# Float32 last expert layers in the last two blocks, and another order of the last projections and sums in the second pass

**Profiler page.** The page is one execution under the profiler, slowest core; times in us unless marked ns, Lnnn a source line. Parts: engine busy times, 40 slices in busy tenths (PEclk is TensorE's granted clock), DMA queues, the critical chain, the costliest instruction groups (busy, mean ns, idle before and its releaser), DMA issues.

```text
span 1067.3 us, 19825 instructions
## 1 busy us (share of the span) xinstructions
PE 993.9 (93%) x5902; PEld 530.3 (50%) x5902; DVE 732.2 (69%) x1673; ACT 598.7 (56%) x925; POOL 254.5 (24%) x363
## 2 busy tenths in 40 slices
PE   4789999999887999999999999989999999999986
PEld 1334444444344646555555656554555555555553
DVE  4778788777446586868787886655755746646477
ACT  4565666665446364737374654422764845737467
POOL 0421222212111424353534434140001010010000
PEclk9989999999999999999999999999999999999989
DMA  9999999999699394949486674817476575574300
GB/s 369 415 417 378 402 387 391 392 393 386 259 402 404 115 335 170 359 169 364 172 311 224 247 286 147 308 67 236 154 232 202 177 250 167 199 248 152 129 11 11
DMA packets 75561, 278.54 MB, mean 261 GB/s; under 512 B 8448, under 2 KB 8448, under 8 KB 75136
## 3 DMA queue, kind: packets, MB, share of 16 engines
q1 hardware_dynamic: 74304, 270.57, 69.0%
q10 hardware_dynamic: 576, 5.38, 1.2%
q0 software_dynamic: 640, 2.10, 0.5%
HBM read 208.80 MB, written 69.21 MB: 260 GB/s over the span
## 4 chain that ended last, share of the span: by engine, by line
PE 59%; ACT 14%; issue 9%; DVE 8%; DMA 8%; POOL 1%; SPq 0%; DVEq 0%; ACTq 0%; POOLq 0%
PE acc_ps L393 31%; PE b_ps L393 24%; DMA ring<-adj_dram 8%; ACT wide L1063 3%; ACT union L1061 3%; DVE x L1540 3%; ACT union L1069 1%; PE tr_ps L393 1%; ACT wide L1071 1%; DVE union L1523 1%; DVE halves L330 1%; PE b_ps L593 1%; ACT L979 1%; DVE stats L1107 1%; ACT halves L322 1%
## 5 line engine op out<-in xcount | busy, mean ns | idle before, releaser
L393 PE MATMUL acc_ps<-ring,feat 128*128 128x512 f16 x768 | 183.0, 381 | 3.5 <-DVE feat L1326 2.6
L330 DVE TENSOR_TENSOR halves<-ring,halves 128x1024 f16<-128x1024 f32 x128 | 151.8, 1219 | 50.1 <-ACT halves L322 49.6
L322 ACT ACTIVATE halves<-ring 128x1024 f16<-128x1024 f32 x128 | 131.2, 1050 | 61.0 <-DMA ring<-adj_dram 35.2
L393 PEld LDWEIGHTS acc_ps<-ring,feat 128*128 128x128 f16 x768 | 73.8, 99 | 87.3 <-issue 14.7
L393 PE MATMUL acc_ps<-halves,feat 128*128 128x512 f16 x384 | 93.1, 395 | 23.5 <-DVE halves L330 15.2
L330 DVE TENSOR_TENSOR union<-ring,union 128x1024 f16<-128x1024 f32 x64 | 87.2, 1381 | 28.0 <-ACT union L322 27.9
L393 PE MATMUL acc_ps<-halves,sup 128*128 128x512 f16 x384 | 91.8, 383 | 5.6 <-DVE halves L330 2.9
L393 PE MATMUL acc_ps<-union,feat 128*128 128x512 f16 x384 | 88.4, 379 | 0.8 <-DVE union L330 0.8
L393 PE MATMUL acc_ps<-ring,sup 128*128 128x512 f16 x384 | 89.0, 379 | 0.0
L256 POOL TENSOR_TENSOR spare<-neg_half 128x1 f32<-128x1 f32 x72 | 41.8, 581 | 185.0 <-DVE deg L1218 123.1
L1604 POOL TENSOR_TENSOR rstd<-var,neg_half 128x4 f32<-128x4 f32 x24 | 31.8, 1327 | 203.9 <-DVE var L1115 203.9
(11 more groups left out here) (220 smaller groups left out, 1779.9 us busy)
## 6 DMA issues: line engine op xcount, KB each, us to landing
ring<-adj_dram SPq DMA_DIRECT2D x192, 512.0 KB, 6.8
ring<-saved_halves SPq DMA_DIRECT2D x192, 512.0 KB, 5.1
saved_halves<-halves SPq DMA_DIRECT2D x96, 512.0 KB, 6.5
saved_halves<-union SPq DMA_DIRECT2D x32, 512.0 KB, 6.5
side<-x_dram SPq DMA_DIRECT2D x4, 512.0 KB, 6.4
out_dram<-x POOLq DMA_DIRECT2D x8, 256.0 KB, 3.9
x<-x_dram ACTq DMA_DIRECT2D x1, 1792.0 KB, 14.6
par<-par_dram ACTq DMA_DIRECT2D x1, 1666.5 KB, 9.4
```

Source lines behind the costliest of these rows:

```text
L322: nc.scalar.activation(buffer(ph, q)[:, 0], ring[:, q % SLOTS], ACT.Copy).then_inc(hi_done, 1)
L330: dve.tensor_tensor(buffer(ph, q)[:, 1], ring[:, q % SLOTS], buffer(ph, q)[:, 0], ALU.subtract).then_inc(lo_done, 1)
L393: return nc.tensor.matmul(o, l, r, start=start, stop=stop, **k)
```

**Starting point.**

| | before |
|---|---|
| median of 3 runs | 1067.6 us (1065.77 to 1068.18) |
| profiled execution, its own time | 1069.34 us |
| profiled execution, span | 1067.3 us |
| TensorE busy (PE) | 993.9 us, 93% |
| VectorE busy (DVE) | 732.2 us, 69% |
| ScalarE busy (ACT) | 598.7 us, 56% |
| GpSimd busy (POOL) | 254.5 us, 24% |

**Reference program.**

```python
x = x + gnn0(layernorm(x), adj)      # normalized adjacency times (x W^T + b)
x = x + mamba2(layernorm(x))         # in-projection, 4-tap conv, SSD scan in chunks of 128, gated RMS norm, out-projection
x = x + gnn1(layernorm(x), x2, adj)  # adj @ x and adj @ x2, each through 3 relu layers, then merged
x = x + experts(layernorm(x))        # 8 experts of 3 layers, weighted by a softmax:
    h = relu(bn(einsum('bfd,edh->bfeh', x, W1) + b1))
    h = relu(bn(einsum('bfeh,ehk->bfek', h, W2) + b2))
    y = einsum('bfeh,ehd->bfed', h, Wo) + bo
    einsum('bfed,fe->bfd', y, w)     # w = softmax(x @ Wr + br), per row
```

**Patch.** In the last two blocks the second expert layer's result is kept once, in float32 (`h2_32`): ScalarE writes it in one activation, VectorE takes no difference, and the last layer is one float32 matmul a tile in place of three float16 ones. In the second pass the projections take turns in `tr_ps` and `b2`; that of tile 2 moves behind the last strips, except at the seam; the running sums move from `b5` to `b2`, so that the waits for `dec` and `dece` move from the decay exponents to the score matmul behind them. At the seam VectorE updates `x` and takes the sums of a tile before it normalizes the tile before.

```diff
+        h2_32 = [union[:, i, BT:] for i in range(3)]
...
 # chunk_scores
                 wait(pe, p1["ee"], n)
-                wait(pe, p1["dec"], a + 1)
-                wait(pe, p1["dece"], 2 * a + 2)
                 wait(pe, p1["rows"], 3 * a + 3)
...
                 wait(pe, p1["m"], n)
+                wait(pe, p1["dec"], a + 1)
+                wait(pe, p1["dece"], 2 * a + 2)
                 mm(b2[:, 0:P], bs[:, cc], cs[:, cc]).then_inc(p1["gt_ps"], 1)
...
-            def chunk_project(a, c):
+            def chunk_project(b, a, c):
                 n = C * a + c
                 wait(pe, p1["yT"], n + 1)
-                wait(pe, p1["x2"], n)
+                wait(pe, p1["x2"], n - 1)
+                if c % 2:
+                    wait(pe, p1["m"], C * b)
+                bk = (tr_ps, b2)[c % 2]
                 for k in range(2):
-                    ins = mm(tr_ps[:, 0:D], y_t[c % 2][:, k * P:(k + 1) * P], w_ol[:, k, :], start=(k == 0), stop=(k == 1))
+                    ins = mm(bk[:, 0:D], y_t[c % 2][:, k * P:(k + 1) * P], w_ol[:, k, :], start=(k == 0), stop=(k == 1))
...
-                norm_fill = 2 if isinstance(b, int) and b == 1 else 5
+                norm_fill = 3 if isinstance(b, int) and b == 1 else 5
...
                     wait(pe, p1["da"], b)
-                    mm(b5[:, CH:2 * CH], tri[:], da[:]).then_inc(p1["cums_ps"], 1)
+                    wait(pe, p1["xbc"], 3 * a + 2)
+                    mm(b2[:, CH:2 * CH], tri[:], da[:]).then_inc(p1["cums_ps"], 1)
...
-                    mm(b5[:, 2 * CH:3 * CH], pc("last"), acum).then_inc(p1["end_ps"], 1)
+                    mm(b2[:, 2 * CH:3 * CH], pc("last"), acum).then_inc(p1["end_ps"], 1)
...
                     chunk_turn(a, 3)
-                    chunk_project(a, 2)
+                    if seam:
+                        chunk_project(b, a, 2)
                 fill(14, G)
                 if before:
-                    chunk_project(a, 3)
+                    if not seam:
+                        chunk_project(b, a, 2)
+                    chunk_project(b, a, 3)
...
-            def expert_out(a, e):
+            def expert_out(a, e, exact):
                 n = E * a + e
-                wait(pe, p2["h2_lo"], n + 1)
                 wait(pe, p2["acc"], C * (n - 1))
                 bk = (b2, b7)[e % 2]
+                if exact:
+                    wait(pe, p2["h2"], n + 1)
+                    for c in range(C):
+                        ins = mm(bk[:, c * D:(c + 1) * D], h2_32[e % 3][:, c * P:(c + 1) * P], experts_stage[:, 2 * E + e, :])
+                    ins.then_inc(p2["wo_ps"], 1)
+                    return
+                wait(pe, p2["h2_lo"], n + 1)
...
 # ScalarE, iter1
-                wait(act, p1["rest"], b)
-                A(dece[:, 1:3].rearrange("p k n -> p (k n)"), b5[:, CH:3 * CH], ACT.Exp).then_inc(p1["dece"], 1)
+                wait(act, p1["end_ps"], b)
                 wait(act, p1["dec"], b)
+                A(dece[:, 1:3].rearrange("p k n -> p (k n)"), b2[:, CH:3 * CH], ACT.Exp).then_inc(p1["dece"], 1)
...
 # ScalarE, experts (exact in the last two blocks)
                     wait(act, p2["wo_ps"], n - 2)
+                    if exact:
+                        A(h2_32[k % 3], src, ACT.Relu, scale=bn_s[:, E + k:E + k + 1], bias=bn_f[:, E + k:E + k + 1]).then_inc(p2["h2"], 1)
+                        return
...
 # VectorE, iter1
-                        if seam and c:
-                            tile_apply(c - 1)
-                        V.scalar_tensor_tensor(out=x[:, t0 + c, :], in0=tr_ps[:, 0:D], scalar=rms[:, c:c + 1], in1=x[:, t0 + c, :],
-                                               op0=ALU.mult, op1=ALU.add).then_inc(p1["x2"], 1)
+                        V.scalar_tensor_tensor(out=x[:, t0 + c, :], in0=(tr_ps, b2)[c % 2][:, 0:D], scalar=rms[:, c:c + 1],
+                                               in1=x[:, t0 + c, :], op0=ALU.mult, op1=ALU.add).then_inc(p1["x2"], 1)
                         if seam:
                             tile_sums(c)
+                            if c == C - 1:
+                                tile_lo(0)
+                            if c:
+                                tile_apply(c - 1)
...
-            for c in range(C - 1):
-                tile_lo(c)
+            tile_lo(1)
             tile_apply(C - 1)
-            tile_lo(C - 1)
+            tile_lo(2)
+            tile_lo(3)
...
 # VectorE, experts
-                if 3 <= step < E + 3:
+                if 3 <= step < E + 3 and not exact:
                     out_lo(a, step - 3)
```

More of the change, by code:

```diff
@@ L683, in iter1 @@
                     chunk_turn(a, 1)
-                    chunk_project(a, 0)
+                    chunk_project(b, a, 0)
                     chunk_outputs(a, 3)
                     chunk_turn(a, 2)
-                    chunk_project(a, 1)
+                    chunk_project(b, a, 1)
                 fill(13, 14)
@@ L808, in iter2 @@
                 for e in range(E + 4):
-                    experts(a, e)
+                    experts(a, e, last)
                     if not last:
@@ L823, in iter2, with experts @@
                 assert at == G, at
-            def experts(a, e):
+            def experts(a, e, exact):
                 if e < E:
@@ L835, in experts @@
                 if e >= 4:
-                    expert_out(a, e - 4)
+                    expert_out(a, e - 4, exact)
             iter2(1)
@@ L842, in _ @@
             for e in range(E + 4):
-                experts(NB - 1, e)
+                experts(NB - 1, e, True)
         @block.scalar
@@ L1391, in iter1 @@
                 wait(dve, p1["cums_ps"], b)
-                V.tensor_copy(ac, b5[:, CH:2 * CH]).then_inc(p1["cols"], 1)
+                V.tensor_copy(ac, b2[:, CH:2 * CH]).then_inc(p1["cols"], 1)
                 taps(0, 3)
@@ L1399, in iter1 @@
                 wait(dve, p1["cols"], b)
-                V.tensor_tensor(dec[:], b5[:, 2 * CH:3 * CH], ac, ALU.subtract).then_inc(p1["dec"], 1)
+                V.tensor_tensor(dec[:], b2[:, 2 * CH:3 * CH], ac, ALU.subtract).then_inc(p1["dec"], 1)
                 wait(dve, p1["rows"], 3 * a + 1)
@@ L1541, in gathered, with experts @@
                                            in1=x[:, t0 + c, :], op0=ALU.mult, op1=ALU.add).then_inc(p2["acc"], 1)
-            def experts(a, step):
+            def experts(a, step, exact):
                 if step >= 5:
@@ L1563, in iter2 @@
                         turned_lo(b)
-                    experts(a, step)
+                    experts(a, step, last)
                     if last and step == 8:
@@ L1593, in _ @@
             for step in range(E + 5):
-                experts(NB - 1, step)
+                experts(NB - 1, step, True)
         @block.gpsimd
```

**Effect.** Faster: a run takes 1.7% less time than it did.

| | before | after |
|---|---|---|
| median | 1067.7 us | 1049.4 us (1047.7 to 1050.55) |
| ratio | | 0.9827 (0.9815 to 0.984) |
| profiled execution, span | 1067.3 us | 1048.5 us |
| TensorE, VectorE, ScalarE busy | 993.9, 732.2, 598.7 us | 990.4, 721.8, 588.6 us |

A forecast was written before the change was run, and what follows sets the result against it. The prediction saw the last two blocks bound by waits through ScalarE, then VectorE, and the second pass by a nearly always busy TensorE. It took off 6 + 3 + 4 + 2 = 15 us, giving 1052.5 us, range 1046 to 1060.

The forecast's parts named there:

- The wait for `dece` before the first decay exponents: Second pass: TensorE waits 0.59 us for `dece` in each of eight blocks, 4.7 us, of which 4 us were taken.
- Moving the projection of tile 2 behind the strips I count as nothing.: Second pass, change of blocks: what TensorE gains, VectorE loses by its update and three sums falling there; counted as nothing.
- The seam, 2 us from one wait of 1.94 us: Seam: tile 2's projection waits 1.94 us for VectorE's update of `x`; two banks and the new order free 2 us.
- The last block, 6 us, all of ScalarE's 0.78 us an expert: Last block: eight experts, each without a 0.78 us activation, free about 6.2 us of ScalarE, taken in full as 6 us.
- TensorE neither gains nor loses much: Experts' last layers: twelve float16 matmuls take 0.87 us, four float32 products 1.05 us with modelled end; no term counted.
- The last block but one, 3 us, with its idle 4.4 us as the bound: Block before the last: TensorE has at most 4.4 us idle, of which the forecast took 3 us.
- The experts priced by ScalarE's activation, with no term for VectorE's difference: Last two blocks: gain reckoned from ScalarE's 0.78 us activation; VectorE's 0.61 us difference, also on the chain, got no separate gain.

**Why the prediction was right, and which of its terms were mis-sized.**

The forecast was 1052.5 us (1046 to 1060), the sum of 15 us taken off in four places; measured are 1049.4 us, 18.3 less than before. The main cause is what the forecast named: TensorE, busy for 93% of the span, stood still for other engines at a few recurring places, and the change took those waits away: TensorE's idle time went from 73.4 to 58.1 us, 15.3 us less, while its busy time went down by 3.5 us only. 13.0 us of it came from the second pass with its seam and 7.4 us from the experts, by the lengths of the same stretches in both traces (less 1.6 us that the first and third pass took longer). With the expert layers alone put back, the kernel took 1056.6 us. That the sum came so near is in part luck: the last block, taken as 6 us, gave 3.0, and the rest of the kernel gave 15.8 us where the forecast had 9.

- *The wait for `dece` before the first decay exponents, 8 x 0.59 us, taken as 4 us.* Right in mechanism, and near in size. ScalarE makes `dece` after a table load of 1.28 us, and with the sums in another bank the exponents no longer stand behind it. With the sums put back in the old bank TensorE waited 0.5 us for it in each of the six middle blocks of the second pass, a block took 48.75 instead of 48.23 us, and the kernel 1055.2 us (its runs 1052.5 to 1059.7). Over those six blocks this is 3.1 us; for the first block no trace shows a gain from it.
- *"Moving the projection of tile 2 behind the strips I count as nothing."* This step failed. TensorE had idled 0.4 us at each change of blocks until ScalarE had copied the accumulator, and the second projection now fills that time; VectorE's later update and sums cost 0.1 us. With this projection put back ahead of the strips a block took 0.3 us more, 48.55 us, and the kernel 1051.1 us. The two parts together are 0.8 of the 0.97 us that a middle block became shorter. The forecast set VectorE's loss equal to TensorE's gain; measured they are 0.1 and 0.4 us.
- *The seam, 2 us from one wait of 1.94 us.* Mis-sized: the last block with the seam became 4.4 us shorter. The forecast priced TensorE's wait, but it was the first link of a loop that ran once a tile: VectorE normalizes a tile when GpSimd has its power (the variance to the power -1/2), only then updates the next tile of `x`, sums it, and GpSimd starts the next power. Before, this took 2.20 us a tile, and the first turn began with 2.59 us of waiting. With the update ahead of the normalization the loop opens, and the last update follows the one before it by 1.58 us (705.87 to 707.45). It starts 46.4 us after the second pass's last copy of the accumulator (707.45 less 661.1), 49.4 us with the old order in the otherwise changed kernel (709.65 less 660.3). That old order alone put back made the seam 4.5 us longer (56.3 against 51.8 us between the two copies of the accumulator) and the kernel 1053.0 us; 1.5 of the 4.5 lie behind the last update, where TensorE then ran at half clock. The second bank, which the forecast had named first, gave nothing there.
- *The last block, 6 us, all of ScalarE's 0.78 us an expert.* Mis-sized: it became 3.0 us shorter, or 4.0 us counted from its gates to the end. Once off the chain, an activation is worth only what the next engine leaves. With four activations an expert took 2.67 us in the middle of the block; without the fourth TensorE's own work, 2.18 us an expert, sets the pace, and the chain of waits runs through TensorE. So an expert gave 0.49 us and not 0.78, and 0.21 of TensorE's 2.18 us came with the change itself, as the next point shows.
- *"TensorE neither gains nor loses much" by the float32 last layers.* This step failed as well. The forecast set 0.87 us for twelve float16 products beside 1.05 us for four float32 ones, both with a modelled end, and put the difference at nothing. Counted to the start of what follows, twelve float16 products took 0.68 us (1047.34 to 1048.02) and four float32 ones take 0.89 us (1030.59 to 1031.48). The 0.21 us cost nothing where TensorE waits anyway, but in the last block TensorE sets the pace. Eight experts make at most 1.7 us, an estimate from these rows: no run keeps float16 last layers with one activation. The Trainium skill, FP8 and Floating Point Precision, section TensorE Precision Notes, has a true float32 product at four passes; the trace agrees, with 0.22 us for a float32 product of 128 columns and 0.057 us for a float16 one.
- *The last block but one, 3 us, with its idle 4.4 us as the bound.* It became 4.4 us shorter, and 2.8 us of this are idle time (4.4 to 1.6 us). The other 1.6 us are busy time, so the idle time was no bound: before, TensorE stood 3.1 us behind VectorE's difference and then ran at half clock to the end of this stretch and beyond (0.50 from 1031.0 to 1036.5 us; 0.92 over the stretch, 1.00 after the change).

```profile
1031.05 1.46 PE L393 MATMUL b_ps<-par,union 128*128 128x128 f16 x12 [3.10 <-DVE union L1523]
```

- *The experts priced by ScalarE's activation, with no term for VectorE's difference.* Too simple. With ScalarE's second activation alone put back the kernel took 1054.8 us, with VectorE's difference alone 1053.4 us: by these times they give away 5.4 and 4.0 of the 7.4 us, so the gain needed both to go.

Open: the first block of the second pass became 2.5 us shorter, but that block took 59.3 to 62.7 us in eight traces, at granted clocks of 0.94 to 1.00. In the kernel before TensorE ran at half clock from 345 to 350 us (0.50), in the changed kernel for part of that time (0.66), and with the wait for `dece` put back not at all (1.00), where the block took 60.0 us. How much of the 2.5 us is the change and how much the clock was not settled.

**What to carry to other kernels.**

On an engine that is busy nearly all the time, look for the short waits that recur with each block, and for work that can be moved into those that stay; here two of 0.65 and 0.4 us made 5 us over six blocks, beside 7.4 us from the work that two other engines were spared at the end. When work is taken off the chain of waits, price it down to the pace of the next engine, and look whether that one must be relieved as well. A group of matmuls is priced by the time to the start of what follows it: with modelled ends the float32 layers looked 0.18 us dearer on 0.87, by starts they were 0.21 us dearer on 0.68, and TensorE was the next engine. An operation that waits for another engine should not stand, in program order, ahead of one that feeds that engine's next input.

**What the runs showed of the hardware beyond this.**

In the last block of the changed kernel the granted clock was down (0.62 from 1024.5 to 1029.0 us) after TensorE had waited 2.32 us for the gates, the softmax weights that VectorE makes. Groups of three float16 matmuls of 512 columns followed each other at 1.28 us (1024.85, 1026.13, 1027.41) instead of 0.65, the levels of 1.2 and 2.4 GHz:

```profile
1024.53 0.52 PE L394 MATMUL b_ps<-union 128*96 128x128 f16 x4 [2.32 <-DVE union L1524]
1024.85 1.49 PE L394 MATMUL b_ps<-xt,par 128*128 128x512 f16 x3
1026.13 1.49 PE L394 MATMUL tr_ps<-union,par 128*128 128x512 f16 x3
```

With VectorE's old order at the seam put back, which leaves the experts as they are, the same wait stood at the same place, and the groups followed at about 0.7 us:

```profile
1028.11 0.42 PE L394 MATMUL b_ps<-union 128*96 128x128 f16 x4 [2.32 <-DVE union L1522]
1028.38 0.81 PE L394 MATMUL b_ps<-xt,par 128*128 128x512 f16 x3
1029.07 0.82 PE L394 MATMUL tr_ps<-union,par 128*128 128x512 f16 x3
```

So it was with the sums put back, with the projection of tile 2 put back, and with the second activation put back. The three kernels with the changed kernel's expert code took 23.1 us each from the gates to the end, the changed kernel 24.0. The slow groups held TensorE up by 1.6 us, and the end came 0.9 us later: so much of the difference between two traces here is the clock's and not the change's. The Trainium skill, TensorE: Matmul & The Clock Gate, section "Wait — 56ns, not 53.3ns?", has 426.7 ns between the starts of matmuls of 512 columns at the low level and 215.7 ns at the high one; three of them make 1.28 and 0.65 us, as in the trace.
